# Two transformer-like graph layers on one core: the second layer's attention product in 65- and 33-column matmuls, its halves added on VectorE, and a new order of the work

### What is the reference?

```python
def layer_0(x, adj):                      # 4 edge types, each with a value projection
    q, k = heads(x @ Wq + bq), heads(x @ Wk + bk)
    attn = softmax(q @ k.T / sqrt(32))
    out = sum((attn * (adj == r)) @ heads(x @ Wv[r] + bv[r]) for r in range(4))
    x = ln(x + out @ Wo + bo, g1, beta1)
    return ln(x + gelu(x @ W1 + b1) @ W2 + b2, g2, beta2)      # W1: 256 -> 1024

def layer_1(x, adj):
    q, k, v = heads(x @ Wq), heads(x @ Wk), heads(x @ Wv)
    e = q @ k.T
    e = where(e >= 0, e, 0.2 * e)
    h = softmax(where(adj > 0, e, -9e15)) @ v
    out = concat([layernorm(h, g1, b1), x]) @ Wffn.T           # Wffn.T: 512 -> 256
    return layernorm(out, g2, b2) + x
```

### What was edited?

For each head `attend_1` multiplied the transposed probabilities (high part) by the values' high part, again by their low part, and the low part of the probabilities by the high values: three products of 33 columns into the same columns. Now the high and the low values of a head lie side by side (`v1` is [G, HEADS, 2, 33], set to ones throughout at the start), so one product of 65 columns gives rows, sum and the low half beside them, and a second of 33 columns adds the low probabilities. The last head does not fit into the bank's 512 columns so, and takes three products into one place. VectorE adds the halves of seven heads with a reduction over pairs, copies the last head, and takes the reciprocal with a stride; GpSimd scales. The norm of the attended rows goes from `tensor_scalar` to `scalar_tensor_tensor` with the second factor broadcast. The negated maximum goes from VectorE to ScalarE. The table of banks is a new one, and all five engines' lists of steps are in a new order; TensorE's is shown, those of the others are left out.

```diff
...
-CONSTANTS = 9
+CONSTANTS = 8
...
 PE_BANKS = [
-    ("h_0", 0, 3, "h_gelu", 4, 1),
-    ("h_1", 2, 3, "h_gelu", 4, 2),
-    ("h_2", 4, 3, "h_gelu", 4, 3),
-    ("k1", 1, 4, "k1_sb", 1, 1),
-    ("q1", 5, 4, "q1_sb", 1, 1),
-    ("o0_0", 1, 2, "o0_added", 2, 1),
-    ("s1_0", 5, 4, "p1_max", 4, 1),
-    ("s1_1", 0, 4, "p1_max", 4, 2),
-    ("s1_2", 2, 4, "p1_max", 4, 3),
-    ("s1_3", 3, 4, "p1_max", 4, 4),
-    ("o0_1", 6, 2, "o0_added", 2, 2),
-    ("h_3", 4, 3, "h_gelu", 4, 4),
-    ("s0_0", 6, 1, "p0_exp", 4, 1),
+    ("q0", 5, 1, "q0_sb", 1, 1),
+    ("v1", 0, 5, "v1_lo", 1, 1),
+    ("h_0", 7, 3, "h_gelu", 4, 1),
+    ("h_1", 4, 3, "h_gelu", 4, 2),
+    ("h_2", 1, 3, "h_gelu", 4, 3),
+    ("k1", 2, 4, "k1_sb", 1, 1),
+    ("q1", 7, 4, "q1_sb", 1, 1),
+    ("o0_0", 5, 2, "o0_added", 2, 1),
+    ("s1_0", 4, 4, "p1_max", 4, 1),
+    ("s1_1", 7, 4, "p1_max", 4, 2),
+    ("s1_2", 1, 4, "p1_max", 4, 3),
+    ("s1_3", 2, 4, "p1_max", 4, 4),
+    ("o0_1", 0, 2, "o0_added", 2, 2),
+    ("h_3", 6, 3, "h_gelu", 4, 4),
+    ("o1_0", 0, 5, "o1_added", 2, 1),
+    ("o1_1", 7, 5, "o1_added", 2, 2),
+    ("s0_0", 4, 1, "p0_exp", 4, 1),
     ("s0_1", 1, 1, "p0_exp", 4, 2),
     ("s0_2", 5, 1, "p0_exp", 4, 3),
-    ("s0_3", 0, 1, "p0_exp", 4, 4),
-    ("o1_0", 7, 5, "o1_scaled", 2, 1),
+    ("s0_3", 3, 1, "p0_exp", 4, 4),
     ("v0_0", 2, 1, "v0_lo", 4, 1),
-    ("v0_1", 4, 1, "v0_lo", 4, 2),
-    ("o1_1", 3, 5, "o1_scaled", 2, 2),
-    ("v0_2", 7, 1, "v0_lo", 4, 3),
-    ("v0_3", 3, 1, "v0_lo", 4, 4),
+    ("v0_1", 6, 1, "v0_lo", 4, 2),
+    ("v0_2", 0, 1, "v0_lo", 4, 3),
+    ("v0_3", 7, 1, "v0_lo", 4, 4),
+    ("y0", 1, 2, "x1_ready", 1, 1),
+    ("f", 4, 3, "x2_ready", 1, 1),
+    ("k0", 2, 0, "k0_sb", 1, 1),
+    ("w", 3, 5, "out_ready", 1, 1),
     ("edges", 6, 1, "p0_masked", 4, 4),
...
-        v1 = sb("v1", [2, G, HEADS, DH + 1], F16)
+        v1 = sb("v1", [G, HEADS, 2, DH + 1], F16)
...
                     pe.wait_ge(S["v1_lo"], m + 1)
                     pe.wait_ge(S[f"pT1_in_{g}"], 16 * m + 16)
                     for hd in range(HEADS):
-                        at = hd * (DH + 1)
-                        last = products(ps(f"o1_{g}")[:, at:at + DH + 1],
-                                        [([pT1[:, g, s, hd] for s in range(2)], [v1[:, t, g, hd] for t in range(2)])])
+                        at, values = hd * 2 * (DH + 1), v1[:, g, hd].rearrange("p s d -> p (s d)")
+                        o = ps(f"o1_{g}")[:, at:min(at + 2 * DH + 1, BANK)]
+                        if hd < HEADS - 1:
+                            nc.tensor.matmul(o, pT1[:, g, 0, hd], values[:, 0:2 * DH + 1], start=True, stop=False)
+                        else:
+                            nc.tensor.matmul(o[:, 0:DH + 1], pT1[:, g, 0, hd], v1[:, g, hd, 0], start=True, stop=False)
+                            nc.tensor.matmul(o[:, 0:DH], pT1[:, g, 0, hd], v1[:, g, hd, 1, 0:DH], start=False, stop=False)
+                        last = nc.tensor.matmul(o[:, 0:DH + 1], pT1[:, g, 1, hd], v1[:, g, hd, 0], start=False, stop=True)
                     last.then_inc(S["o1_ps"], 1)
...
                 def steps(n):
+                    if live(n - 1):
+                        queries_keys_0(n - 1, 'q0', wq0)
+                    if live(n - 5):
+                        values_1(n - 5)
                     if live(n - 3):
                         hidden(n - 3, 0)
                         hidden(n - 3, 1)
                         hidden(n - 3, 2)
                     if live(n - 4):
-                        queries_keys_1(n - 4, "k1", wk1)
-                        queries_keys_1(n - 4, "q1", wq1)
+                        queries_keys_1(n - 4, 'k1', wk1)
+                        queries_keys_1(n - 4, 'q1', wq1)
                     if live(n - 2):
                         attend_0(n - 2, 0)
                     if live(n - 4):
@@ -664,32 +672,27 @@
                         attend_0(n - 2, 1)
                     if live(n - 3):
                         hidden(n - 3, 3)
+                    if live(n - 5):
+                        attend_1(n - 5, 0)
+                        attend_1(n - 5, 1)
                     if live(n - 1):
                         scores_0(n - 1)
-                    if live(n - 5):
-                        attend_1(n - 5, 0)
-                    if live(n - 1):
                         value_biases_0(n - 1, (0, 1))
                         values_0(n - 1, 0)
-                    if live(n - 5):
-                        attend_1(n - 5, 1)
-                    if live(n - 1):
                         values_0(n - 1, 1)
                         value_biases_0(n - 1, (2, 3))
-                        transpose_edges(n - 1)
                         values_0(n - 1, 2)
                         values_0(n - 1, 3)
                     if live(n - 2):
                         output_projection(n - 2)
                     if live(n - 3):
                         feed_forward(n - 3)
-                    if live(n - 4):
-                        values_1(n - 4)
+                    if live(n):
+                        queries_keys_0(n, 'k0', wk0)
                     if live(n - 5):
                         last_product(n - 5)
-                    if live(n):
-                        queries_keys_0(n, "k0", wk0)
-                        queries_keys_0(n, "q0", wq0)
+                    if live(n - 1):
+                        transpose_edges(n - 1)
...
-                def leaky_max_1(m):
+                def negated_leaky_max_1(m):
                     act.wait_ge(S["p1_max"], 4 * m + 4)
-                    if past(m):
-                        act.wait_ge(S["p1_nmax"], m)
                     nc.scalar.activation(p1_lmax[:], p1_max[:], ACT.Prelu, alpha=ALPHA).then_inc(S["p1_lmax"], 1)
+                    act.wait_ge(S["p1_lmax"], m + 1)
+                    nc.scalar.activation(p1_nmax[:], p1_lmax[:], copy, scale=-1.0).then_inc(S["p1_nmax"], 1)
...
-                        last = nc.scalar.activation(v1[:, 0, g, :, 0:DH],
+                        last = nc.scalar.activation(v1[:, g, :, 0, 0:DH],
...
-                def negated_max_1(m):
-                    dve.wait_ge(S["p1_lmax"], m + 1)
-                    if past(m):
-                        dve.wait_ge(S["p1_exp"], 4 * m)
-                    V_.tensor_scalar(p1_nmax[:], p1_lmax[:], -1.0, None, ALU.mult).then_inc(S["p1_nmax"], 1)
...
-                        last = low(v1[:, 1, g, :, 0:DH], ps("v1")[:, g * D:(g + 1) * D].rearrange("p (h d) -> p h d", d=DH),
-                                   v1[:, 0, g, :, 0:DH])
+                        last = low(v1[:, g, :, 1, 0:DH], ps("v1")[:, g * D:(g + 1) * D].rearrange("p (h d) -> p h d", d=DH),
+                                   v1[:, g, :, 0, 0:DH])
...
-                    made, per = {"y0": ("y0_added", 1), "f": ("f_added", 1), "o1": ("o1_scaled", 2), "w": ("w_ps", 1)}[name]
+                    made, per = {"y0": ("y0_added", 1), "f": ("f_added", 1), "o1": ("o1_scaled", 1), "w": ("w_ps", 1)}[name]
...
-                        V_.tensor_scalar(o1[:, g], o1[:, g], mv[:, g, 0:1], mv[:, g, 1:2], ALU.subtract,
-                                         ALU.mult).then_inc(S["o1_normed"], 1)
+                        V_.scalar_tensor_tensor(o1[:, g], o1[:, g], mv[:, g, 0:1], mv[:, g, 1:2].broadcast_to([P, D]),
+                                                ALU.subtract, ALU.mult).then_inc(S["o1_normed"], 1)
...
-                def rows_and_sum(g):
-                    return ps(f"o1_{g}")[:, 0:HEADS * (DH + 1)].rearrange("p (h d) -> p h d", d=DH + 1)
-
-                def recip_1(m):
-                    for g in range(G):
-                        dve.wait_ge(S["o1_ps"], 2 * m + g + 1)
-                        V_.reciprocal(o1_rsum[:, g].unsqueeze(2), rows_and_sum(g)[:, :, DH:DH + 1]).then_inc(S["o1_recip"], 1)
-
-                def attention_scaled_1(m):
+                def attention_added_1(m, g):
+                    dve.wait_ge(S["o1_ps"], 2 * m + g + 1)
                     if past(m):
                         dve.wait_ge(S["oT1_lo"], m)
-                    for g in range(G):
-                        dve.wait_ge(S["o1_recip"], 2 * m + g + 1)
-                        V_.tensor_tensor(o1[:, g].rearrange("p (h d) -> p h d", d=DH), rows_and_sum(g)[:, :, 0:DH],
-                                         o1_rsum[:, g].unsqueeze(2).broadcast_to([P, HEADS, DH]), ALU.mult).then_inc(S["o1_scaled"], 1)
+                    o, whole = ps(f"o1_{g}"), (HEADS - 1) * 2 * (DH + 1)
+                    V_.reciprocal(o1_rsum[:, g], o[:, DH:whole + DH + 1:2 * (DH + 1)]).then_inc(S["o1_recip"], 1)
+                    V_.tensor_reduce(o1[:, g, 0:D - DH], o[:, 0:whole].rearrange("p (h s d) -> p h d s", s=2, d=DH + 1)[:, :, 0:DH],
+                                     AX_X, ALU.add)
+                    V_.tensor_copy(o1[:, g, D - DH:D], o[:, whole:whole + DH]).then_inc(S["o1_added"], 1)
...
+                def attention_scaled_1(m):
```

(133 more changed lines are left out.)

119 lines of the change are left out of this document (17 added, 102 removed).

### Where does the old version spend its time?

How to read it: one execution, slowest core, us unless ns; L and a number is a source line. 1 busy time by engine, 2 the same in 40 slices (tenths; PEclk the granted TensorE clock), 3 DMA queues, 4 the chain that set the end, 5 groups by cost and what they waited for, 6 DMA issues and landing times.

```text
span 2362.9 us, 82437 instructions
## 1 busy us (share of the span) xinstructions
PE 2257.5 (96%) x30016; PEld 1832.1 (78%) x30016; DVE 2062.3 (87%) x5580; ACT 2133.4 (90%) x6027; POOL 2006.5 (85%) x2133
## 2 busy tenths in 40 slices
PE   4799999999999999999999999999999999999973
PEld 2578888877878878888888887888888888788762
DVE  5679999999999999999999998999999999899963
ACT  4699999999999999999999999999999999999962
POOL 5678888888988988988888888888888888888863
PEclk8899999999999999999999999999999999999996
DMA  6447767676676776767767777677676676776643
GB/s 169 81 83 124 124 120 125 117 128 121 121 126 119 123 129 115 124 124 120 121 121 129 120 122 128 114 124 131 112 126 125 118 122 122 127 123 120 113 82 63
DMA packets 950390, 280.97 MB, mean 119 GB/s; under 512 B 879073, under 2 KB 949473, under 8 KB 949986
## 3 DMA queue, kind: packets, MB, share of 16 engines
q1 hardware_dynamic: 946816, 273.32, 66.4%
q10 hardware_dynamic: 3170, 2.37, 0.3%
HBM read 40.12 MB, written 16.78 MB: 24 GB/s over the span
## 4 chain that ended last, share of the span: by engine, by line
PE 72%; POOL 6%; ACT 5%; DMA 3%; issue 3%; DVE 1%; SPq 1%; ACTq 0%; POOLq 0%; DVEq 0%
PE bank L475 56%; PE bank L576 8%; PE bank L543 5%; ACT p L775 2%; DMA yT<-x_rows 1%; DMA pT<-p1h 1%; PE bank L526 1%; POOL p0h L1222 1%; PE bank L506 1%; POOL x_rows L1222 1%; POOL p1h L1222 1%; POOL o_rows L1222 1%; ACT L775 1%; POOL x2b L1323 1%; POOL edge_rows L1247 1%
## 5 line engine op out<-in xcount | busy, mean ns | idle before, releaser
L989 DVE TENSOR_TENSOR pm<-pT,bank 128x4096 f16<-128x4096 f16 x256 | 570.3, 2269 | 3.3 <-DMA pT<-p0h 3.3
L475 PE MATMUL bank<-wv,xT 128*128 128x512 f16 (+1 forms) x2304 | 460.1, 345 | 0.0
L775 ACT ACTIVATE p<-bank,p_nmax 128x128 f32<-128x128 f32 x1024 | 365.2, 388 | 4.1 <-DVE p_nmax L980 3.4
L475 PE MATMUL bank<-yT,w 128*128 128x256 f16 x3072 | 358.5, 274 | 7.2 <-DMA yT<-x_rows 4.7
L1222 POOL TENSOR_TENSOR p0h<-p,p0h 128x512 f16<-128x512 f32 x256 | 298.5, 1166 | 59.6 <-ACT p0h L848 59.4
L475 PE MATMUL bank<-w,h 128*128 128x256 f16 x3072 | 347.4, 273 | 0.2 <-POOL h L1222 0.2
L475 PEld LDWEIGHTS bank<-wv,xT 128*128 128x128 f16 x2304 | 213.7, 98 | 163.0 <-issue 17.7
L475 PEld LDWEIGHTS bank<-yT,w 128*128 128x128 f16 x3072 | 296.1, 98 | 45.2 <-issue 10.5
L475 PEld LDWEIGHTS bank<-w,h 128*128 128x128 f16 x3072 | 301.4, 98 | 35.9 <-issue 0.3
L1222 POOL TENSOR_TENSOR h<-h_f,h 128x512 f16<-128x512 f32 (+1 forms) x257 | 300.7, 1170 | 25.4 <-ACT h L744 21.5
L762 ACT ACTIVATE p<-p,p_nmax 128x128 f32<-128x128 f32 x1024 | 318.6, 393 | 0.7 <-DVE p_nmax L974 0.7
(11 more groups left out here) (107 smaller groups left out, 5001.2 us busy)
## 6 DMA issues: line engine op xcount, KB each, us to landing
x_sb<-in_x_dram SPq DMA_DIRECT2D x64, 256.0 KB, 3.0
adj_i<-in_adj_dram SPq DMA_DIRECT2D x128, 128.0 KB, 2.7
out_dram<-x2b SPq DMA_DIRECT2D x64, 256.0 KB, 2.6
xT<-x_rows SPq DMA_TRANSPOSE x128, 3.1
pT<-p0h SPq DMA_TRANSPOSE x128, 4.7
oT<-o_rows SPq DMA_TRANSPOSE x128, 3.1
pT<-p1h SPq DMA_TRANSPOSE x128, 5.9
p<-in_L_gnn_W_dram ACTq DMA_DIRECT2D x1, 1024.0 KB, 5.8
```

The lines of the kernel that those rows point to most:

```text
L475: last = nc.tensor.matmul(o, l, r, start=(first and k == 0), stop=(final and k == len(todo) - 1))
L775: last = nc.scalar.activation(p0[r % 2][:, g, c], ps(f"s0_{r}")[:, at:at + P], ACT.Exp, bias=p0_nmax[:, r, g, c:c + 1], accum_out=p0_sum[: ...
L989: V_.tensor_tensor(pm0[g][:, s], pT0[g][:, s].unsqueeze(1).broadcast_to([P, REL, HEADS, P]), edges[:, g].unsqueeze(2).broadcast_to([P, REL ...
```

### What were the times without the change?

| what | value |
|---|---|
| median of 3 executions | 2365.27 us (2363.1 to 2365.66) |
| profiled execution, its own time | 2364.65 us |
| span of its trace | 2362.9 us |
| TensorE matmul busy | 2257.5 us (96%), 30016 matmuls |
| VectorE busy | 2062.3 us (87%) |
| ScalarE busy | 2133.4 us (90%) |
| GpSimd busy | 2006.5 us (85%) |
| TensorE busy in the first 100 us | 55.50 us |
| TensorE busy in the last 103 us | 57.15 us |

### What did the forecast say?

TensorE was taken to bound the steady part; 14 fewer products at 0.028 us save 0.39 us a pair, 25 us over 64 pairs, with other engines fitting, giving 2340 us, range 2328 to 2356 us.

### Faster or slower?

The kernel now needs 3.0% more time.

The changed kernel takes 2434.44 us (2426.73 to 2438.76) beside 2364.18 us for the kernel before on the same chip, a ratio of 1.030 (95% interval 1.0286 to 1.0314): 70 us slower, 1.1 us for each of the 64 pairs. The forecast was 2340 us.

What follows compares the result with a forecast made beforehand.

Steps and rivals of the forecast that it cites:

- Only what TensorE's stream loses shortens the kernel, as long as the others keep up: Steady part: TensorE, busy 498.85 of 500 us, was taken as the bound, so only time removed there counts.
- 14 products less a pair are worth 27 to 29 ns each: Second layer's attended rows on TensorE: 7 fewer matmuls a graph, 0.39 us a pair, 25 us over 64 pairs.
- VectorE comes out between even and 1 us a pass less: VectorE loses two scalings, the negation and norm time, gains two reductions and two copies: near zero to 1 us less.
- the even sum: VectorE's removed and added work was forecast to net near zero to 1 us less a pair.
- GpSimd and ScalarE still fit: GpSimd gains 1.05 us a pair, 89% to about 93%; ScalarE 95% to about 96%; both fit the shorter pass.
- The other side: The outcome that the changed kernel gets slower, chance 0.09.
- strongest rival: New order, ScalarE and GpSimd closer to full: TensorE waits 0.5 us or more every pass, 2375 us; slower had 0.09.

### Why was the prediction wrong?

A saving of 25 us was forecast (2340 us, at most 2356), and the kernel lost 70 us. The main cause is the new order of the lists. With the order, its banks and the small changes beside it (norm form, negation), but with the old products and scaling, the kernel took 2451.6 us against 2364.7 us before, 87 us more. In this order one loop through all engines sets the pass: TensorE's first-layer scores, VectorE's maximum, ScalarE's four rounds of exponentials, GpSimd's low parts, the DMA transposes of probabilities and hidden rows, and TensorE's products up to the next scores. One pass of it ran 35.55 us in the trace, where a pass before took 34.76 us, and TensorE was idle 14.0 us of 500 where it had been idle 1.2. Two places of the order lie in this loop. TensorE does the second layer's attended rows ahead of the scores, and SyncE issues the load of x ahead of the hidden rows' transpose. With the scores first again, and a bank for them that is free, the kernel took 2389.9 us, 45 us less than the changed kernel's 2434.4; with the load of x moved back as well it took 2373.6 us. So the two, with the exchange of two banks, give back 61 of the 70 us.

Point by point:

- **Only what TensorE's stream loses shortens the kernel, as long as the others keep up.** This is the step that failed. It was read from shares of busy time: TensorE at 498.85 of 500 us, ScalarE at 474, VectorE at 458, GpSimd at 444. TensorE did bound the kernel before, but the shares of the others say nothing of loops that pass from engine to engine, in which each has its turn and none is full. In the changed kernel TensorE's part of such a loop, from the hidden product to the next first-layer scores, grew from 12.64 to 13.55 us by the attended rows put ahead of the scores, while the rest of the loop kept its 22 us. In the old order such loops had little room too: with only the products, halves and GpSimd's scaling put in, TensorE had 0.46 us a pass less to do and the kernel took 2389.1 us, 24 us or 0.38 us a pass more.
- **14 products less a pair are worth 27 to 29 ns each.** A little more: a graph's products went from 0.70 us for 24 to 0.47 us for 17, which is 0.46 us a pair where 0.39 us was forecast, and a product of 65 columns started 28 ns after the last, as one of 33 did. But the 0.46 us a pair was TensorE's, and TensorE no longer set the pass. It does not even show in TensorE's busy time, which went from 2257.5 to 2255.4 us in all, probably because short stops between overlapping matmuls took its place. Where these products lay in the loop, ahead of the scores, they did help: the new order takes 2451.6 us without them and 2434.4 us with them.
- **VectorE comes out between even and 1 us a pass less.** The terms: the reductions were sized right (573 ns for an estimated 600) and the norms wrong. The three-operand form took 919 ns on average where `tensor_scalar` took 844, and it was to fall. The saved negation of 823 ns was given back elsewhere (last section). VectorE's busy time rose from 2062.3 to 2104.7 us in all, 0.66 us a pair, and the second layer's mask alone took 0.67 us a pair more (946 ns for 280). And the even sum hid that the new work makes the norm late: in the old order it started 4.97 us after the first reciprocal of the attended rows, and with the new products 5.7 us after it, whether VectorE waited for GpSimd's scaling (2389.1 us) or scaled by itself (2403.6 us).
- **GpSimd and ScalarE still fit.** GpSimd's 1048 ns came as forecast. Such an instruction does not fit free of cost: in the old order, a multiplication of as many columns (1.49 us) with no reader, at the same place, made a kernel go from 2403.6 to 2415.0 us.
- **The other side was told, and priced too low.** The prediction's strongest rival was that the new order makes TensorE wait 0.5 us or more in every pass, with 2375 us. The direction is what came, and TensorE's idle time rose by 0.9 us a pass. The loss was 1.1 us a pass beyond the kernel before. The reason given for it, ScalarE and GpSimd closer to full, is not what came: ScalarE's busy time fell from 473.99 to 467.32 us of 500 and GpSimd's stayed at 444 to 447. The chance of 0.09 was too low for a change that reorders five lists at once while TensorE has no idle time to show how near the next loop is.

The Trainium skill, Perfetto Trace Analysis, "Identifying the Most-Contended Engine", says that the engine with the highest occupancy is the most contended one and to be optimized first, and that TensorE's room is judged by its weight loads and its share of the peak rate, and not by the busy share of its matmuls. By its matmuls (498.85 of 500 us) TensorE was the place to work on, by its weight loads (408.11 of 500 us) it was not full. The runs bear out the caution: 0.46 us a pair less on TensorE did not shorten the kernel in the old order. The Trainium skill, Perfetto Trace Analysis, "Optimization Strategy", says to find the gaps on that engine and which semaphore ends them. This case agrees with that half: the gaps behind the DMA of the hidden rows (28.3 us from 300 to 2200 us, 2.8 us before) led to the loop.

Shown by runs: that the order, with norm form and negation, costs 87 us without the new products, that the place of the scores and of one load are 61 of the 70 us, and that neither removing GpSimd's scaling nor covering VectorE's wait for it brings the saving of the products. What eats the saving in the old order stays open. VectorE's longer stretch from the attended rows to the release of a bank of TensorE (5.70 us for 4.57) is ruled out as the sole cause: with VectorE's steps exchanged so that it took 3.28 us and TensorE no longer waited for it, the kernel took 2396.5 us beside 2389.1. The later norm is only argued. No run took the exchange of banks apart from the place of the scores, or the norm form and the negation apart from the order, and the remaining 10 us above the kernel before stay unexplained.

### What carries over to other kernels?

In a software pipeline over engines with fixed lists, an engine that is full hides every loop that is nearly as long as the pass, so before a change is priced by the full engine's time, follow the chain from that engine's product back to its own next wait (here scores, maximum, exponentials, low part, transposes, hidden product) and compare its sum with the pass. Work put into such a loop costs up to its whole duration, also on the engine that saves work (the attended rows of 0.95 us cost 0.70 us a pass, a load of 0.57 us about 0.25 us). Covering one wait only helps if no other loop is as long, as the run with VectorE's steps exchanged shows; and when a step is moved ahead, look at who releases its PSUM bank: the scores moved alone gave back 11 us, with a free bank 45 us. Split a change that reorders and computes anew, since the order was 87 us of loss that the product's numbers could not show.

### What did the runs show of the hardware that had not been expected?

A small instruction of VectorE took several times its own time beside one of GpSimd. The negation of 128x16 values in the kernel before, and GpSimd's instruction at that time (timeline):

```profile
1186.80 0.85 DVE L974 TENSOR_SCALAR p_nmax<-p_lmax 128x16 f32<-128x16 f32 x1
...
1186.45 1.16 POOL L1222 TENSOR_TENSOR o_rows<-o,o_rows 128x512 f16<-128x512 f32 x1 [0.89 <-ACT o_rows L854]
```

and in the old order with the new products, where GpSimd started beside it and not before it:

```profile
1198.38 0.16 DVE L979 TENSOR_SCALAR p_nmax<-p_lmax 128x16 f32<-128x16 f32 x1
...
1198.39 1.16 POOL L1221 TENSOR_TENSOR o_rows<-o,o_rows 128x512 f16<-128x512 f32 x1 [1.21 <-ACT o_rows L859]
```

It ended at 1187.65, just after GpSimd's instruction (1187.61), and took 0.85 us; started ahead of it, it took 0.16 us. On average over 300 to 2200 us it took 797 ns in the first kernel and 193 ns in the second. The changed kernel got rid of this negation, and the mask of the second layer, also a `tensor_scalar`, took its place beside GpSimd: 280 ns on average before, 946 ns after, over 300 to 2200 us. The Trainium skill, SBUF — State Buffer, "Who interferes with whom", says that `tensor_scalar` can enter a mode of VectorE that needs the ports shared with GpSimd, and that whoever issues second is blocked until the first is done. The first case above agrees. In the second, GpSimd came second by 0.01 us and took its usual 1.16 us, so that a block on its side does not show. So the time of such an instruction belongs to where it stands in the order and not to the instruction, and removing it need not save it.
